# Low parts of five output chunks formed by accumulating DMAs, with seven pairs of weight buffers and biases added by DMA

## The chip, the cores and the metric

The kernel runs on the 8 cores of one Trainium2 chip, all with the same program; cores do not exchange data. The metric is the device time in microseconds (us) of the slowest core. A core has TensorE (PE), VectorE (DVE), ScalarE (ACT), GpSimd (POOL) and SyncE (SP, which here only issues DMAs).

## The reference

One pre-layer-norm transformer block in float32, cut to what matters (4 sequences of 512 tokens, D = 1024, 32 heads of 32):

```python
x = x + attn(layernorm(x))      # q, k, v = h @ W.T + b; causal softmax; out @ Wo.T + bo
h = layernorm(x)
# the second layer's weights are looked up: 4 (or 8) bits of qweight choose an entry of lut4 (or lut8)
y_l = einsum('bsi,oi->bso', h, dequant(qweight, lut4, 4))
y_h = einsum('bsi,oi->bso', h, dequant(qweight, lut8, 8))
x = x + where(norm(h) > 64, y_h, y_l) + bias
```

## The kernel before

Two cores share a sequence. Each makes keys and values for its 512 tokens and queries, output and second layer for its own 256 tokens (two tiles t of 128). Every float32 product is made of three matmuls on operands split into a high part (rounded to float32r) and a low part (value minus high): high*high, high*low, low*high.

**Weights come in 40 chunks of 128x1024**: 0 to 23 project q, k and v, 24 to 31 (`WO_CHUNK`) are the attention output's weights, one for each kt, and 32 to 39 (`F_CHUNK`) the second layer's, taken from `ffn_w`. A chunk n goes: SP loads it (`load_w`) to one of two raw buffers; ACT copies it to `w_hi` (`split_hi`); DVE or POOL subtracts to `w_lo` (`split_lo`, `by_vector(n)` says which); PE multiplies. There are `RING` = 3 pairs `w_hi`/`w_lo`, so the copy of chunk n waits until PE has used chunk n-3 (`w_used`). The raw data of chunks 29 to 31 has buffers of its own in `late`.

**Attention runs in slots.** Slot s = 0 to 31 handles head s; slots 32 to 36 finish. The order on each engine is written out by hand. In slot s PE issues scores(s+1), transposes the row maxima of head s (`fill`, L1171), does part of the projections (until slot 22), on even slots multiplies probabilities by values for a pair of heads (`attend`, L1158), and computes the transposed scores of head s (L1141 to L1144). DVE finds the maxima of head s+1 (L817), does a share of the table lookup that builds `ffn_w` (L832, L845), normalises a pair's output (`att`) or splits the transposed output of a group of four heads (`attT_lo`), and in slot 23 last of all the low part of the last keys (L807, `qk_lo_done`). POOL negates the maxima (L554), computes leaves of the lookup (L541) and subtracts some chunks. ACT copies the transposed maxima (`stack`, L712), computes leaves (L666), splits chunks (L640), copies the pair's output (`pair_out`, L730) and takes the exponentials (`probs`, L742).

**The attention output layer** is 16 steps `output_step(kt, t)` of six 128x512 matmuls, for kt = 0 to 7 and two tiles t. Tile 1 accumulates in the banks `q_ps`/`k_ps`, which the projections used before, tile 0 in `score_ps`, which the scores use until slot 31. Steps (0,1), (1,1), (2,1) stand at the end of slots 26, 28 and 30, the other 13 after slot 31. Then, for each tile, DVE adds the output to `x1` and takes mean and variance (`x1_statistics`), POOL computes 1/sqrt, DVE normalises (`x1_normalize`), PE transposes (`turn_x1`, L1312), ACT makes the high part and DVE the low one (`x1_lo`, L998), and the **second layer** follows with another 16 such steps (L1245). At the end DVE adds `x1` and SP stores.

`x1` (the residual) is loaded by SP in slot 23 (`load_late`), with rows of the two biases `bo` and `fbias` spread over all partitions; POOL adds `bo` in slots 28 and 30 (L620) and `fbias` near the end (L627).

## Time and profile before

| | |
|---|---|
| time, median of 3 runs | 321.04 us (320.51 to 321.9) |
| profiled execution: time, span of its slowest core | 322.91 us, 321.1 us (core 4) |
| spans of the cores | 314.4 to 321.1 us |
| busy, share of the span | PE 84%, DVE 72%, ACT 50%, POOL 45% |
| chain that ended last | PE 48%, DVE 15%, POOL 13%, issue 8%, ACT 7%, DMA 5% |

A busy PE includes the time in which its clock was granted at half rate. The chain of waits is followed back from the last instruction: it names at each moment the engine on which the end depended. Times below are microseconds from the start of core 4's span.

### The profile page before, as it was taken

What the parts mean: (1) busy time and instruction counts of PE and PEld (TensorE: products, weight loads), DVE (VectorE), ACT (ScalarE), POOL (GpSimd) and SP (SyncE); (2) the same over time, 40 slices, a digit from 0 to 9 for tenths busy, and PEclk for the clock granted to TensorE, in tenths of its full rate; (3) what the DMA queues carried; (4) which work ended last, traced back from release to release, by engine and by line L of the source; (5) the groups of instructions that cost most, each with busy time, mean ns of one, the idle gap of its engine ahead of it and who ended that gap; (6) DMA issues with size and microseconds to landing.
All of it is one profiled execution on the core that took longest, in us unless ns stands there. A gap on an engine that the chain in (4) does not pass through costs nothing.

```text
span 321.1 us, 4436 instructions; the slowest of 8 cores (314.4 to 321.1 us)
## 1 busy us (share of the span) xinstructions
PE 268.9 (84%) x1593; PEld 213.1 (66%) x1593; DVE 230.2 (72%) x301; ACT 160.0 (50%) x215; POOL 144.3 (45%) x169
## 2 busy tenths in 40 slices
PE   0487999999989899887997999796688869959992
PEld 0377887887877677675776778674465647737771
DVE  1568688979499977885759597959596677496441
ACT  1224741633854576725855687259326834343510
POOL 4555432552646665463264465452747620147000
PEclk9999999999999999979798999799778999987997
DMA  7888462002355164054262460541578000000012
GB/s 155 191 193 303 118 174 109 10 0 65 76 159 141 46 141 147 12 138 131 53 164 72 97 191 3 122 156 33 143 222 339 4 0 0 2 0 0 2 55 83
DMA packets 16538, 32.50 MB, mean 101 GB/s; under 512 B 7776, under 2 KB 7776, under 8 KB 16512
## 3 DMA queue, kind: packets, MB, share of 16 engines
q1 hardware_dynamic: 16352, 32.07, 35.6%
q8 instruction: 15, 0.25, 0.3%
q0 software_dynamic: 160, 0.10, 0.3%
q14 instruction: 11, 0.09, 0.1%
HBM read 21.67 MB, written 1.05 MB: 71 GB/s over the span
## 4 chain that ended last, share of the span: by engine, by line
PE 48%; DVE 15%; POOL 13%; issue 8%; ACT 7%; DMA 5%; SPq 2%; DVEq 0%; POOLq 0%; ACTq 0%
PE k_ps L1109 9%; PE score_ps L1245 6%; PE score_ps L1206 4%; PE st_ps L1206 3%; PE q_ps L1109 3%; POOL max_cols L554 3%; PE pv_ps L1158 3%; DMA ffn_w<-x 3%; DVE look L832 3%; PE q_ps L1245 2%; DVE ffn_w L832 2%; SPq L434 2%; POOL look L541 2%; DVE row_max L818 2%; POOL w_lo L390 2%
## 5 line engine op out<-in xcount | busy, mean ns | idle before, releaser
L541 POOL TENSOR_SCALAR look<-low_bit,lut_diff,lut 128x1024 f32<-128x1024 f32 x30 | 49.3, 1646 | 35.6 <-DVE low_bit L854 23.6
L554 POOL TENSOR_SCALAR max_cols<-row_max 128x2 fp32r<-128x2 f32 x32 | 29.6, 926 | 73.3 <-DVE row_max L818 73.0
L832 DVE COPY_PREDICATED look<-masks,look 128x1024 int32<-128x1024 uint16 x32 | 44.8, 1400 | 18.8 <-POOL look L541 18.6
L832 DVE COPY_PREDICATED ffn_w<-masks,look 128x1024 int32<-128x1024 uint16 x24 | 38.0, 1582 | 0.6
L640 ACT ACTIVATE w_hi<-w_raw 128x1024 fp32r<-128x1024 f32 x21 | 22.2, 1058 | 25.6 <-DMA w_raw<-w_chunks 19.2
L742 ACT ACTIVATE probs<-st_ps 128x768 f32<-128x768 f32 x32 | 25.9, 810 | 15.1 <-PE st_ps L1144 14.7
L666 ACT ACTIVATE look<-low_bit,lut,lut_diff 128x1024 f32<-128x1024 f32 x22 | 27.2, 1239 | 8.8 <-DVE ffn_w L832 8.5
L1109 PE MATMUL k_ps<-xT_hi,w_hi 128*128 128x512 f32 (+1 forms) x72 | 29.4, 408 | 1.3 <-POOL w_lo L390 1.3
L1158 PE MATMUL pv_ps<-probs,values 128*33 128x256 f32 (+1 forms) x256 | 25.4, 343 | 2.8 <-ACT probs L742 2.8
L1109 PE MATMUL k_ps<-xT_lo,w_hi 128*128 128x512 f32 (+1 forms) x72 | 27.4, 381 | 0.0
L1109 PE MATMUL k_ps<-xT_hi,w_lo 128*128 128x512 f32 (+1 forms) x72 | 27.2, 378 | 0.0
L845 DVE TENSOR_TENSOR masks<-words,places 128x1024 uint16<-128x1024 uint16 x32 | 27.0, 858 | 0.0
L712 ACT ACTIVATE stack<-tr_ps 4x256 fp32r<-4x256 f32 x32 | 12.1, 377 | 29.6 <-PE tr_ps L1171 29.3
L390 POOL TENSOR_TENSOR w_lo<-w_raw,w_hi 128x1024 fp32r<-128x1024 f32 x10 | 24.3, 2426 | 4.6 <-ACT w_hi L640 2.7
L817 DVE TENSOR_REDUCE row_max<-score_ps 128x1 f32<-128x256 f32 x32 | 13.3, 417 | 15.1 <-PE score_ps L1130 15.1
L1109 PE MATMUL q_ps<-xT_hi,w_hi 128*128 128x256 f32 x64 | 21.8, 340 | 2.2 <-DVE xT_lo L802 1.4
L1171 PE MATMUL tr_ps<-identr,max_cols 128*100 128x128 f32 x64 | 12.8, 285 | 12.4 <-POOL max_cols L556 5.6
L1158 PEld LDWEIGHTS pv_ps<-probs,values 128*33 128x33 f32 x256 | 13.9, 115 | 13.4 <-issue 3.4
L1141 PE MATMUL st_ps<-stack 100*128 100x128 f32 (+1 forms) x128 | 22.8, 303 | 0.0
L818 DVE TENSOR_REDUCE row_max<-score_ps 128x1 f32<-128x512 f32 x32 | 21.8, 682 | 0.0
L1109 PE MATMUL q_ps<-xT_hi,w_lo 128*128 128x256 f32 x64 | 19.6, 307 | 0.0
L1109 PE MATMUL q_ps<-xT_lo,w_hi 128*128 128x256 f32 x64 | 19.6, 306 | 0.0
(198 smaller groups left out, 687.8 us busy)
## 6 DMA issues: line engine op xcount, KB each, us to landing
w_raw<-w_chunks SPq DMA_DIRECT2D x21, 512.0 KB, 4.4
stack<-qk_parts SPq DMA_DIRECT2D x96, 96.0 KB, 2.2
early<-w_chunks SPq DMA_DIRECT2D x8, 512.0 KB, 6.6
ffn_w<-x SPq DMA_DIRECT2D x4, 512.0 KB, 5.1
late<-w_chunks SPq DMA_DIRECT2D x3, 512.0 KB, 13.5
late<-x SPq DMA_DIRECT2D x2, 512.0 KB, 6.9
out<-values SPq DMA_DIRECT2D x4, 256.0 KB, 3.2
words<-qweight SPq DMA_DIRECT2D x8, 64.0 KB, 3.8
```

The source lines that it names most:

```text
L390: eng.tensor_tensor(lo, raw, hi, ALU.subtract).then_inc(w_lo_done[by_vector(n)], 1)
L541: pool.tensor_scalar(look_buffer(o, LEAF_TO[j]).bitcast(F32), low_bit[:, :], lut_diff[:, o, j:j + 1], lut[:, o, 2 * j:2 * j + 1], ALU.mult ...
L554: pool.tensor_scalar(hi, row_max[par][:, :], -1.0, None, ALU.mult).then_inc(neg_max_hi, 1)
L666: act.activation(look_buffer(o, LEAF_TO[j]).bitcast(F32), low_bit[:, :], ACT.Identity, bias=lut[:, o, 2 * j:2 * j + 1], scale=lut_diff[:, ...
L742: act.activation(probs[s % PROBS][:, :], st_ps[:, 0:6 * P], ACT.Exp, scale=SCALE)\
L818: dve.tensor_reduce(row_max[par][:, 1:2], score_ps[:, 512:1024], AXIS.X, ALU.max).then_inc(max_done, 1)
L832: dve.copy_predicated(dst, masks[plane][:, :], src).then_inc(dq_done, 1)
L845: dve.tensor_tensor(masks[plane][:, :].rearrange("p (s h) -> p s h", s=SPAN), halves.unsqueeze(1).to_broadcast([P, SPAN, D // SPAN]), plac ...
L1109: return pe.matmul(proj_bank(n % 2)[:, t0:t1], w[:, kt * P:(kt + 1) * P], xt[:, kt, t0:t1], start=start, stop=(i == STEPS - 1 and t1 == (Q ...
L1141: pe.matmul(st_ps[:, at:at + QN - q0], ks[:, tile * P:(tile + 1) * P], qs[:, q0:QN], start=(at % 512 == 0), stop=False)
L1158: mm = pe.matmul(pv_ps[rows, q0:QN], values[:, tile, 2 * pair + place, :], probs[(2 * pair + place) % PROBS][:, at:at + QN - q0], start=(i ...
L1245: mm = pe.matmul(banks[OUT_BANKS[2 * t + half]], a[:, kt, tokens], w[:, half * 512:(half + 1) * 512], start=(kt == 0 and part == 0), stop= ...
```

## The change

**Chunks 27 to 31** (`by_dma`) are no longer subtracted by DVE. ACT writes the high part and then, in a second activation, the high part of the negated raw chunk to `w_lo`; POOL issues a DMA that adds the raw chunk to it (`accum_op=ALU.add`), and PE waits for that DMA (`w_added`). All of them pass through the two raw buffers now; a load waits for the accumulation that reads its buffer.

**Seven pairs** (`pair_home`) serve chunks from 24 on. Pairs 3 to 6 lie in tensors that are spent by then: `qk_parts`, two in `xT_hi`, one in `stack0`.

**The output steps** are in another order: tile 0 now has the banks `q_ps`/`k_ps` and its steps kt = 0 to 4 stand in slots 23, 25, 27, 29 and 31; eleven steps are left after slot 31. Tile 0 is complete four steps before tile 1. The second layer does tile 0's steps 0 to 6 first.

**The biases** are added to `x1` by accumulating DMAs from POOL's queue: `bo` in slots 30 and 32, `fbias` after the normalisation.

```diff
+PAIRS_LATE = RING + 4
+def pair_home(n):
+    return (n - WO_CHUNK) % PAIRS_LATE if n >= WO_CHUNK else n % RING
+def by_dma(n):
+    return WO_CHUNK + RING <= n < F_CHUNK
...
+        w_hi += [w_parts[:, 0], xT_pairs[0], xT_pairs[2], w_stack[:, 0]]
+        w_lo += [w_parts[:, 1], xT_pairs[1], xT_pairs[3], w_stack[:, 1]]
-        OUT_BANKS = (0, 1, 4, 5)
+        OUT_BANKS = (4, 5, 0, 1)
...
-                if s % 2 == 0 and n < WO_CHUNK + RING:
+                if s % 2 == 0:
                     load_w(n)
...
-                if s == slot_of_step(2 * GROUPS * STEPS - 1) + 1:
-                    load_late()
-            for n in range(WO_CHUNK + RING, RAW_LAST):
-                load_w(n)
+                if s in (HEADS - 6, HEADS - 4):
+                    load_late((s - HEADS + 6) // 2)
+            load_w(F_CHUNK - 1)
...
-                if n is not None and not by_vector(n):
+                if n is not None and by_dma(n):
+                    pool.wait_ge(w_hi_done, n + 1)
+                    pool.dma_start(w_lo[pair_home(n)], raw_chunk(n), accum_op=ALU.add)\
+                        .then_inc(w_added[n - WO_CHUNK - RING], 16)
+                elif n is not None and not by_vector(n):
                     split_lo(pool, n)
-                    pool.tensor_tensor(x1[t], x1[t], bo_all, ALU.add).then_inc(x_bias_done, 1)
+                    pool.dma_start(x1[t], bo.partition_broadcast(P), accum_op=ALU.add).then_inc(x_bias_done[t], 16)
...
-                pool.tensor_tensor(x1[t], x1[t], fb_all, ALU.add).then_inc(x1_kept, 1)
+                pool.dma_start(x1[t], fbias.partition_broadcast(P), accum_op=ALU.add).then_inc(x1_kept[t], 16)
...
+                    high = act.activation(w_hi[pair_home(n)], raw_chunk(n), ACT.Copy)
+                    if by_dma(n):
+                        high = act.activation(w_lo[pair_home(n)], raw_chunk(n), ACT.Copy, scale=-1.0)
+                    high.then_inc(w_hi_done, 1)
...
-            early = {HEADS - 2 * (RING - kt): (kt, OWN - 1) for kt in range(RING)}
-            early.update({HEADS + kt: (kt, 0) for kt in range(RING)})
+            early = {HEADS - 9: [(0, 0)], HEADS - 7: [(1, 0)], HEADS - 5: [(2, 0)], HEADS - 3: [(3, 0)],
+                     HEADS - 1: [(4, 0)], HEADS: [(0, 1)], HEADS + 1: [(5, 0), (1, 1)],
+                     HEADS + 3: [(2, 1), (6, 0)], HEADS + 4: [(3, 1)]}
```

PE at the end of slot 23 before (transposed scores of head 23, then the scores of head 25):

```order
L1143 MATMUL st_ps<-mask_kq,identb 128x128
L1144 MATMUL st_ps<-mask_kq,identb 128x128
L1127 MATMUL score_ps<-stack 128x256
L1128 MATMUL score_ps<-stack 128x512
L1129 MATMUL score_ps<-mask_qk,identb 128x128
L1130 MATMUL score_ps<-mask_qk,identb 128x128
```

and after:

```order
L1164 MATMUL st_ps<-mask_kq,identb 128x128
L1165 MATMUL st_ps<-mask_kq,identb 128x128
L1266 MATMUL q_ps<-w_hi,attT_hi 128x512
L1266 MATMUL q_ps<-w_lo,attT_hi 128x512
L1266 MATMUL q_ps<-w_hi,attT_lo 128x512
L1266 MATMUL k_ps<-w_hi,attT_hi 128x512
L1266 MATMUL k_ps<-w_lo,attT_hi 128x512
L1266 MATMUL k_ps<-w_hi,attT_lo 128x512
L1148 MATMUL score_ps<-stack 128x256
L1149 MATMUL score_ps<-stack 128x512
L1150 MATMUL score_ps<-mask_qk,identb 128x128
```

The six matmuls of step (0,0) now stand between the two, and the first of them waits for `qk_lo_done`, DVE's last instruction of slot 23.

ACT in slots 29 and 30 before (`pair_out` is the pair's output, `probs` the exponentials):

```order
L712 ACTIVATE stack<-tr_ps 4x256
L666 ACTIVATE look<-low_bit,lut,lut_diff 128x1024
L742 ACTIVATE probs<-st_ps 128x768
L712 ACTIVATE stack<-tr_ps 4x256
L666 ACTIVATE look<-low_bit,lut,lut_diff 128x1024
L730 ACTIVATE pair_out<-pv_ps 128x256
L742 ACTIVATE probs<-st_ps 128x768
```

and after:

```order
L738 ACTIVATE stack<-tr_ps 4x256
L692 ACTIVATE look<-low_bit,lut,lut_diff 128x1024
L768 ACTIVATE probs<-st_ps 128x768
L738 ACTIVATE stack<-tr_ps 4x256
L692 ACTIVATE look<-low_bit,lut,lut_diff 128x1024
L662 ACTIVATE xT_hi<-w_raw 128x1024
L665 ACTIVATE xT_hi<-w_raw 128x1024
L756 ACTIVATE pair_out<-pv_ps 128x256
L768 ACTIVATE probs<-st_ps 128x768
```

The two copies of chunk 29 (to `xT_hi`, which holds its pair) now stand ahead of `pair_out` and of slot 30's `probs`; slots 26 and 28 have the same for chunks 27 and 28. The copies before stood after slot 32.

POOL from slot 29 to its last work in the slots, before:

```order
L554 TENSOR_SCALAR max_cols<-row_max 128x2
L556 TENSOR_TENSOR max_cols<-row_max,max_cols 128x2
L554 TENSOR_SCALAR max_cols<-row_max 128x2
L556 TENSOR_TENSOR max_cols<-row_max,max_cols 128x2
L620 TENSOR_TENSOR late<-late 128x1024
L541 TENSOR_SCALAR look<-low_bit,lut_diff,lut 128x1024 x2
```

and after:

```order
L563 TENSOR_SCALAR max_cols<-row_max 128x2
L565 TENSOR_TENSOR max_cols<-row_max,max_cols 128x2
L625 DMA xT_hi<-w_raw 128x1024
L563 TENSOR_SCALAR max_cols<-row_max 128x2
L565 TENSOR_TENSOR max_cols<-row_max,max_cols 128x2
L633 DMA late<-bo 128x1024
L550 TENSOR_SCALAR look<-low_bit,lut_diff,lut 128x1024
L625 DMA xT_hi<-w_raw 128x1024
L550 TENSOR_SCALAR look<-low_bit,lut_diff,lut 128x1024
L633 DMA late<-bo 128x1024
L625 DMA w_stack<-w_raw 128x1024
L625 DMA w_lo<-w_raw 128x1024
```

The two additions of `bo` are gone, and six DMAs are issued between and after the leaves.

## Rows read from the trace of the kernel before

**Rows 1.** Chain of waits in time order: start us, duration us, what; slot 24.

```profile
220.97 0.38 ACT stack L712
...
221.38 1.24 ACT look L666
...
223.97 0.38 ACT attT_hi L735
```

**Rows 2.** Timeline of PE, end of slot 23: start, busy, line, shape, count.

```profile
218.80 0.22 PE L1144 MATMUL st_ps<-mask_kq,identb 128*128 128x128 bf16 x1
218.82 0.36 PE L1127 MATMUL score_ps<-stack 98*128 98x256 f32 x1
```

**Rows 3.** Timeline of DVE, slots 23, 28 and 29; brackets: idle before, releaser.

```profile
220.27 1.20 DVE L390 TENSOR_TENSOR w_lo<-w_raw,w_hi 128x1024 fp32r<-128x1024 f32 x1
221.40 0.73 DVE L807 SCALAR_TENSOR_TENSOR qk_parts<-k_ps,bias,qk_parts 128x512 fp32r<-128x512 f32 x1
...
241.84 0.42 DVE L817 TENSOR_REDUCE row_max<-score_ps 128x1 f32<-128x256 f32 x1 [1.51 <-PE score_ps L1130]
...
247.16 0.42 DVE L817 TENSOR_REDUCE row_max<-score_ps 128x1 f32<-128x256 f32 x1 [0.44 <-PE score_ps L1130]
```

**Rows 4.** Timeline of PE, first and last of slot 28's output step.

```profile
244.55 0.48 PE L1245 MATMUL q_ps<-w_hi,attT_hi 128*128 128x512 f32 x1
...
246.04 0.60 PE L1186 MATMUL tr_ps<-ident,ffn_w 128*128 128x128 f32 x4
```

**Rows 5.** Timeline of ACT, slots 28 to 32.

```profile
243.89 0.39 ACT L730 ACTIVATE pair_out<-pv_ps 128x256 f32<-128x256 f32 x1 [1.26 <-PE pv_ps L1158]
...
252.59 0.39 ACT L730 ACTIVATE pair_out<-pv_ps 128x256 f32<-128x256 f32 x1
...
255.13 0.38 ACT L712 ACTIVATE stack<-tr_ps 4x256 fp32r<-4x256 f32 x1 [1.10 <-PE tr_ps L1171]
...
256.81 0.81 ACT L742 ACTIVATE probs<-st_ps 128x768 f32<-128x768 f32 x1
...
261.81 1.06 ACT L640 ACTIVATE w_hi<-w_raw 128x1024 fp32r<-128x1024 f32 x1 [0.92 <-PE score_ps L1245]
```

**Rows 6.** Timeline of PE, slot 32, start and end of the second layer.

```profile
257.67 1.50 PE L1158 MATMUL pv_ps<-probs,values 128*33 128x256 f32 x16 [1.12 <-ACT probs L742]
...
284.05 1.09 PE L1312 MATMUL st_ps<-ident,look 128*128 128x128 f32 x8 [1.16 <-DVE look L796]
287.87 0.80 PE L1245 MATMUL score_ps<-w_hi,xT_lo 128*128 128x512 f32 x1 [2.73 <-DVE xT_lo L998]
...
314.80 0.39 PE L1245 MATMUL k_ps<-w_hi,xT_lo 128*128 128x512 f32 x1
```

**Rows 7.** Timeline of DVE between the two layers.

```profile
277.01 1.29 DVE L984 TENSOR_TENSOR late<-score_ps,late 128x512 f32<-128x512 f32 x2 [1.96 <-PE score_ps L1245]
...
282.81 1.18 DVE L796 TENSOR_SCALAR look<-late,ln_mv,ln_rs 128x1024 f32<-128x1024 f32 x1 [0.36 <-POOL ln_rs L536]
```

**Rows 8.** Windows: us, busy PE, PEld, DVE, ACT, POOL; granted clock, DMA share, GB/s.

```profile
288.00:294.00 6.00, 6.00 (x17) 4.55 (x18) 5.09 (x3) 0.00 (x0) 4.75 (x6) 0.52 0.00 0
294.00:315.00 21.00, 20.53 (x90) 15.77 (x88) 9.63 (x15) 8.46 (x11) 2.36 (x1) 1.00 0.08 27
```

**Rows 9.** DMA issues: engine, count, KB each, median us to landing.

```profile
w_raw<-w_chunks SPq DMA_DIRECT2D x21, 512.0 KB, 4.4
stack<-qk_parts SPq DMA_DIRECT2D x96, 96.0 KB, 2.2
...
stack<-rows POOLq DMA_DIRECT2D x2, 48.0 KB, 7.6
```

**Rows 10.** Instructions of line 572: POOL's time in issuing a DMA, min/median/max ns.

```profile
L572 POOL DMA_DIRECT2D stack<-rows x2: 577/690/804, 2.2 to 3.0; - x2
```

**Rows 11.** Timeline of POOL, slots 27 and 30, the same operation.

```profile
238.74 0.58 POOL L554 TENSOR_SCALAR max_cols<-row_max 128x2 fp32r<-128x2 f32 x1 [0.97 <-DVE row_max L818]
...
252.06 1.17 POOL L554 TENSOR_SCALAR max_cols<-row_max 128x2 fp32r<-128x2 f32 x1 [2.93 <-DVE row_max L818]
```

178 lines of the change are left out of this document (89 added, 89 removed).

## The prediction, made before the changed kernel ran

> **What bounds the kernel now.** Read the chain of waits first: PE has 48% of it, so more than half of the end depends on others. In the slots the chain goes from engine to engine. In slot 24 it runs over ACT's copy of the transposed maxima, its lookup leaf and `attT_hi` [rows 1], and DVE waits again and again for PE's scores [rows 3]. So a slot lasts as long as a round through PE, DVE, POOL and ACT, and work put into that round counts even on an engine that is half idle. The timeline of PE shows the other kind of stretch: from slot 32's attend at 257.67 (call this moment S) to the first matmul of the second layer at 287.87, 30.2 us, PE works nearly without pause, except for waits of 1.16 and 2.73 us between the layers [rows 6]. Last come the windows: from 288 to 294 us, right after those waits, PE's clock was granted at 0.52, close to the lower of its two levels (1.2 GHz), and from 294 to 315 at 1.00, the upper one of 2.4 GHz [rows 8].
>
> **Part 1: step (0,0) in slot 23.** It needs the banks `q_ps` and `k_ps`, and so DVE's low part of the last keys. DVE does that last in its slot, at 221.40 plus 0.73, so at 222.1 [rows 3]. PE's last matmul of slot 23 begins at 218.80 and the scores of head 25 follow at 218.82 [rows 2]. After the change PE waits from 219.0 to 222.2. A step takes 244.55 to 246.04, 1.5 us, or 1.4 once six matmuls follow one another without a gap [rows 4]; I use 1.4. So the scores start at 223.6 instead of 218.8, and with them everything that PE has queued behind: the transpose of the maxima, attend, st. ACT's copy of the maxima goes from 220.97 to about 224.5, 3.6 us later, and the leaf, chunk 26's copy and `attT_hi` behind it [rows 1] come as much later. About 0.8 us comes back, since DVE's copy into `ffn_w` and POOL's leaf no longer meet there (an estimate). **Slots from 24 on: +2.8 us.**
>
> **Part 2: slots 26 to 31.** Two things enter the round. Step (2,0) stands at the end of slot 27 and (3,0) of slot 29, each ahead of scores for which DVE waits: it was idle 1.51 us for those of head 29 [rows 3], so 1.4 us goes through. And ACT gets two copies of 1.06 us [rows 5] ahead of `pair_out` in slots 26, 28 and 30. In slot 28 it waited 1.26 us there, in slot 30 nothing [rows 5]; in slot 26, where all engines wait for POOL, I take the copies as hidden. Followed through: slot 27's step 1.4; slot 28's pair 2.1 less 1.26, 0.8; less DVE's pause of 0.44 ahead of the next maxima [rows 3]; slot 29's step 1.4; slot 30's pair 2.1; less ACT's wait of 1.10 for the maxima of slot 31 [rows 5]. That is 1.4+0.8-0.4+1.4+2.1-1.1 = 4.2 us at the exponentials of head 31, which began at 256.81 and which S follows. **S: +4.2 us.** Lower bound: 2.1, slot 30's pair alone, if the steps hide in PE's waits. Upper bound: 2.8 for the steps and all six copies, 6.4 us, less 1.26, 7.9. I take the walk along the queues, since it names the place of each. The steps that stood in slots 26, 28 and 30 go away, but DVE was busy when their scores came. POOL's two additions go too; they lay beside the round, because S depended on ACT.
>
> **Part 3: from S to the second layer.** PE has to do attend (1.5), seven steps (0,1), (5,0), (1,1), (2,1), (6,0), (3,1), (7,0) of 1.4, and transposes and waits for DVE of 2.1, an estimate from 257.67 to the gap-free run of steps: tile 0 is done at S+13.4. From there DVE's adds and statistics and POOL's square root took from 277.01 to the normalisation at 282.81, 5.8 us [rows 7]. To that come 0.1 of handing over ahead and 0.3 for the two splits that DVE now does in between, 1.2 for the normalisation [rows 7], and, estimated from the 1.09 us of eight transposes [rows 6] and the sizes of the copies, 0.9 until the first half is transposed, 1.2 on ACT and 0.7 on DVE: 10.2 us. PE has tile 1's last four steps (5.6) and the two weight transposes beside it, some 7.5 us, and `turn_x1`, so it still waits a little over 1 us. The second layer starts at S+13.4+10.2 = S+23.6, before S+30.2. **-6.6 us.** Of these 2.8 are the two steps fewer after S, the rest mostly the two waits of [rows 6].
>
> **Part 4: the accumulating DMAs.** No row shows one. Let L be the time from POOL's issue to PE's permission. Two raw buffers make a chain: DMA 29, then load 31 into the buffer that it read, ACT's two copies, DMA 31. DMA 29 is issued in slot 31, after a DMA for `bo` and a leaf, at about S-2.7; it lands at S-2.7+L; load 31 takes 4.4 [rows 9], the copies 2.1, DMA 31 again L. So chunk 31 is ready at S+3.9+2L (with 0.1 for handing over), and PE wants it for (7,0) at S+12.0. The wait is 2L-8.1 if L is over 4.05. The nearest rows: POOL needed 0.69 us to issue a DMA [rows 10]; SP's plain load of 512 KB landed in 4.4, copies inside SBUF of 96 KB in 2.2, and POOL's own of 48 KB, issued beside the first loads, in 7.6 [rows 9]. Bounds 2.2 and 7.6. I take 4.4+0.7 = 5.1, the row of the same size. **+2.1 us.** The DMAs of chunks 27 and 28 have over 7 us, those of the biases over 10, so they cost only POOL's 0.7 each, and POOL's queue holds nothing urgent behind them but leaves.
>
> POOL's row for one and the same two-column operation is 0.58 us alone and 1.17 beside DVE's predicated copies [rows 11]: something that DVE does holds POOL up. The Trainium skill, SBUF — State Buffer (SBUF: two separate sides), says that a DVE operation in a two-port mode locks GpSimd out and thereby stops it from writing the descriptors of its own DMAs. That would lengthen L where DVE looks up, in slots 31 to 34. The skill's DMA: Bandwidth & Descriptors (Anatomy of one DMA) gives on the other side 2.0 us plus the bytes at 436 GB/s for a DMA from GpSimd, an estimate of 3.2 us for 512 KB; then part 4 would be nothing and the sum +0.1.
>
> **Part 5: the second layer.** Before, it took from 287.87 to 315.2, 27.3 us [rows 6]: sixteen steps of 1.4 (22.4), transposes 1.1, 6 us at 0.52 of the clock, of which 2.9 are lost [rows 8], and 0.9 of small pauses and the last matmul's own end. Tile 1's normalised rows are now wanted only after seven steps of tile 0; DVE and POOL need about 11 us from S+23.5, and these steps with `turn_x1` take 11.0, so no wait. Of the small pauses one before tile 1 goes: **-0.3 us**. The stretch at 0.52 I leave as it is, because PE still waits more than 1 us before it. If it went, 2.9 us more would be gained. The additions of `fbias` on POOL end long before the last ones on DVE in both kernels, so they cost nothing.
>
> **Sum.** 2.8+4.2-6.6+2.1-0.3 = +2.2 us on the profiled execution's 322.9, so 325.1. The median is 1.9 below that execution: 321.0+2.2 = 323.2 us.
>
> **Rival A, the tail wins.** The walk in part 2 sums delays that may partly overlap. With its lower bound of 2.1 and L under 4.05 the sum is 2.8+2.1-6.6-0.3 = -2.0: 319.0 us; without the half clock after 288 also 316.1. For it: part 3 is plain counting of steps and waits on PE, and POOL gives up two additions of 128x1024. Against it: ACT stood in the chain of waits in the very slots into which the copies go.
>
> **Rival B, the DMA chain decides.** If an accumulation needs as long as POOL's row, 7.6, the wait at (7,0) is 7.1 instead of 2.1, and the kernel comes to 328.2 us. It decides from L of about 4 on, and each further microsecond costs two. For it: reading two sources and the row of 7.6; against it: that row stems from the busiest time of the queues, and here nothing else is loaded.
>
> **Rival C, a balance.** With L near 4 and part 2 near 4, the sum is 0 to +0.5: 321.3 us, not to be told from before.
>
> **Chances.** The forecast with its neighbourhood (322 to 326) 0.42, rival A 0.32, rival B 0.13, rival C 0.13. A measurement can tell about 0.5%, 1.6 us, from no change. Faster by more: rival A and a little, 0.33; within: C and the lower edge of the forecast, 0.21; slower: 0.46. The range from 317.0 to 328.0 takes in most of A and all but the end of B.
>
> **What would show it.** In slot 23 the timeline of PE must show a wait of some 3 us for DVE's low part of the last keys ahead of the first `q_ps<-w_hi,attT_hi`; the exponentials of head 31 must come some 7 us later (part 1 and 2); the first matmul of the second layer must follow S after 23.6 us plus the wait for chunk 31 (part 3), which the row for step (7,0) shows as a wait for a DMA of 2 us (part 4). If S moves by less than 4 us, part 2 is wrong; if the wait at (7,0) is nothing or over 5, part 4 is. The forecast fails most likely on L or on the slots absorbing ACT's copies.

## The result and the profile after

The changed kernel takes 328.33 us (327.75 to 329.1, 4 runs) against 321.47 us of the kernel before in the same comparison: ratio 1.0207, 95% interval 1.0171 to 1.0242. It is slower by 6.9 us; 2.2 were predicted, and the time lies just outside the range. The profiled execution takes 328.11 us; its slowest core is core 3 with a span of 326.3. The chip has a second, slower state in some executions; ratios and intervals here leave those executions out, while the medians in us include them.

To say where the time went, I read four marks from the timeline of PE on every core: the end of the projections, S (slot 32's attend), the first matmul of the second layer and its last. The table has the medians over the eight cores of each profiled execution. Medians of stages do not add up exactly to those of the ends, and before the change the slots alone take 40.3 to 43.8 us, depending on the core. Each version has one such execution.

| stage, us | before | after | difference | predicted |
|---|---|---|---|---|
| slots: projections' end to S | 42.1 | 52.9 | +10.8 | +7.0 |
| S to the second layer | 29.7 | 27.7 | -2.0 | -4.5 |
| second layer | 27.2 | 24.3 | -2.9 | -0.3 |

The page of the kernel after, its busy times and its chain of waits by engine:

```profile
PE 266.6 (82%) x1593; PEld 211.0 (65%) x1593; DVE 221.9 (68%) x296; ACT 163.4 (50%) x220; POOL 144.4 (44%) x174
...
PE 38%; DVE 18%; POOL 14%; issue 9%; DMA 9%; ACT 8%; SPq 3%; DVEq 0%; POOLq 0%; ACTq 0%
```

DVE has less to do (72% before), DMA stands in the chain with 9% instead of 5%, and PE with 38% instead of 48%: the end depends more on waits between engines.

PE of the kernel after, core 3, end of slot 23, slot 24 and, from 243.14, step (2,0) in slot 27 (start, duration, engine, line, operation; idle time ahead in brackets); it answers to [rows 2]:

```profile
217.14 0.22 PE L1165 MATMUL st_ps<-mask_kq,identb 128*128 128x128 bf16 x1
220.45 0.77 PE L1266 MATMUL q_ps<-w_hi,attT_hi 128*128 128x512 f32 x1 [3.09 <-issue]
...
223.14 0.41 PE L1148 MATMUL score_ps<-stack 98*128 98x256 f32 x1
...
224.49 2.42 PE L1179 MATMUL pv_ps<-probs,values 128*33 128x256 f32 x16
...
243.14 0.78 PE L1266 MATMUL q_ps<-w_hi,attT_hi 128*128 128x512 f32 x1
...
245.85 1.06 PE L1207 MATMUL tr_ps<-ident,ffn_w 128*128 128x128 f32 x4
```

DVE of the same core, its last instructions of slot 23; they answer to [rows 3]:

```profile
218.47 1.21 DVE L405 TENSOR_TENSOR w_lo<-w_raw,w_hi 128x1024 fp32r<-128x1024 f32 x1
219.60 0.75 DVE L834 SCALAR_TENSOR_TENSOR qk_parts<-k_ps,bias,qk_parts 128x512 fp32r<-128x512 f32 x1
```

The first matmul of step (0,0) starts at 220.45, when DVE's low part of the last keys ends (219.60 plus 0.75): the wait foreseen in part 1, 3.09 us. What was not foreseen is what follows the wait: the step takes from 220.45 to 223.14, 2.7 us instead of 1.4, and attend 2.42 instead of 1.50. Step (2,0), with no wait directly ahead of it, also takes 2.7 us, from 243.14 to 245.85.

The windows of the same core (PE, PEld, DVE, ACT and POOL busy, granted clock, DMA share, GB/s):

```profile
240.00:250.00 10.00, 8.69 (x48) 6.87 (x48) 4.78 (x10) 3.74 (x6) 5.79 (x8) 0.66 0.44 100
250.00:260.00 10.00, 7.20 (x35) 5.67 (x33) 4.48 (x9) 6.03 (x9) 1.67 (x3) 0.69 0.44 113
...
288.00:294.00 6.00, 5.49 (x28) 4.26 (x27) 4.69 (x6) 4.81 (x6) 3.09 (x6) 1.00 0.00 0
```

From 240 to 260 us, where steps (2,0) and (3,0) run, the clock was granted at 0.66 and 0.69; on core 4 of the kernel before it was 1.00 from 244 to 260. But just ahead of that, in slot 27, into which step (2,0) was to go, it was low before the change too (same columns, core 4):

```profile
236.00:244.00 8.00, 6.46 (x45) 4.73 (x43) 5.88 (x11) 2.27 (x5) 5.81 (x9) 0.79 0.81 265
```

From 288 to 294, where [rows 8] have 0.52, it is now 1.00.

PE after S, rows with a wait ahead of them; the last two answer to [rows 6]:

```profile
271.34 0.70 PE L1266 MATMUL q_ps<-xT_hi,attT_hi 128*128 128x512 f32 x2 [0.17 <-DMA xT_hi<-w_raw]
279.23 0.70 PE L1266 MATMUL q_ps<-w_stack,attT_hi 128*128 128x512 f32 x2 [3.47 <-DMA w_stack<-w_raw]
283.71 0.47 PE L1266 MATMUL q_ps<-w_hi,attT_hi 128*128 128x512 f32 x1 [1.21 <-DMA w_lo<-w_raw]
...
293.20 1.09 PE L1333 MATMUL st_ps<-ident,look 128*128 128x128 f32 x8 [0.51 <-DVE look L823]
295.86 0.49 PE L1266 MATMUL q_ps<-w_hi,x1T 128*128 128x512 f32 x1 [1.57 <-DVE x1T L1019]
```

Two waits stand for accumulating DMAs, at step (6,0) with 3.47 and at (7,0) with 1.21; the prediction had only the second. Between the layers PE waits 0.51 and 1.57 instead of 1.16 and 2.73, and the second layer runs at a granted clock of 1.00 from its start.

ACT and POOL around the last two chunks, first ACT (line 665 is the negated copy):

```profile
269.97 1.05 ACT L662 ACTIVATE w_stack<-w_raw 128x1024 fp32r<-128x1024 f32 x1
...
276.73 1.06 ACT L662 ACTIVATE w_hi<-w_raw 128x1024 fp32r<-128x1024 f32 x1 [4.76 <-DMA w_raw<-w_chunks]
277.69 1.04 ACT L665 ACTIVATE w_lo<-w_raw 128x1024 fp32r<-128x1024 f32 x1
```

then POOL's issues of the accumulations of chunks 29, 30 and 31:

```profile
265.31 1.21 POOL L625 DMA_DIRECT2D xT_hi<-w_raw  x1
...
272.26 0.86 POOL L625 DMA_DIRECT2D w_stack<-w_raw  x1 [3.02 <-ACT w_stack L665]
...
279.02 0.86 POOL L625 DMA_DIRECT2D w_lo<-w_raw  x1 [5.90 <-ACT w_lo L665]
```

and SP's issue of the load of chunk 31:

```profile
271.23 0.33 SPq L433 DMA_DIRECT2D w_raw<-w_chunks  x1
```

The chain of part 4 is there link by link: DMA 29 is issued at 265.31, load 31 at 271.23, ACT gets the raw data of chunk 31 at 276.73 and copies twice, DMA 31 is issued at 279.02 and PE goes on at 283.71. Chunk 30 is another matter. Its load was issued at 259.57, so its raw data lay ready long before 269.97, and ACT did not wait for it: the copies stand behind slot 32's `pair_out` and `attT_hi` in ACT's order. DMA 30 is then issued at 272.26, and it took 6.8 us to land. The landing times, from the list of DMA issues on core 3 (KB each, us to landing), answer to [rows 9]:

```profile
w_raw<-w_chunks SPq DMA_DIRECT2D x24, 512.0 KB, 4.0
...
xT_hi<-w_raw POOLq DMA_DIRECT2D x2, 512.0 KB, 5.2
late<-bo POOLq DMA_DIRECT2D x2, 512.0 KB, 5.9
late<-fbias POOLq DMA_DIRECT2D x2, 512.0 KB, 6.2
...
w_stack<-w_raw POOLq DMA_DIRECT2D x1, 512.0 KB, 6.8
w_lo<-w_raw POOLq DMA_DIRECT2D x1, 512.0 KB, 4.6
```

My L of 5.1 was of the right size, except for DMA 30. By the Trainium skill, DMA: Bandwidth & Descriptors (Anatomy of one DMA), I had estimated 3.2 us for 512 KB, with which part 4's sum has no wait at all; the accumulating DMAs measured on this core took 4.6 to 6.8 us, so here the trace decides.

### The profile page after: what moved, and what is told of

The parts are those of the page before. It is cut to its first block, busy times and chain, and to the rows that moved or that the text cites. A ratio compares the mean times of both kernels' runs of the same rounds, so it can differ in the third digit from the quotient of the medians.

```text
span 326.3 us, 4439 instructions; the slowest of 8 cores (320.7 to 326.3 us)
## 1 busy us (share of the span) xinstructions
PE 266.6 (82%) x1593; PEld 211.0 (65%) x1593; DVE 221.9 (68%) x296; ACT 163.4 (50%) x220; POOL 144.4 (44%) x174
## 4 chain that ended last, share of the span: by engine, by line
PE 38%; DVE 18%; POOL 14%; issue 9%; DMA 9%; ACT 8%; SPq 3%; DVEq 0%; POOLq 0%; ACTq 0%
PE k_ps L1130 9%; PE score_ps L1266 3%; POOL look L550 3%; POOL max_cols L563 3%; DVE look L859 3%; PE q_ps L1130 3%; DMA ffn_w<-x 3%; DMA w_raw<-w_chunks 3%; SPq L449 3%; DVE ffn_w L859 3%; DVE row_max L845 2%; PE q_ps L1266 2%; PE pv_ps L1179 2%; POOL w_lo L405 2%; PE k_ps L1266 2%
## 5 line engine op out<-in xcount | busy, mean ns | idle before, releaser
L550 POOL TENSOR_SCALAR look<-low_bit,lut_diff,lut 128x1024 f32<-128x1024 f32 x30 | 50.9, 1703 | 35.4 <-DVE low_bit L881 24.2
L563 POOL TENSOR_SCALAR max_cols<-row_max 128x2 fp32r<-128x2 f32 x32 | 28.9, 902 | 81.0 <-DVE row_max L845 81.0
L859 DVE COPY_PREDICATED look<-masks,look 128x1024 int32<-128x1024 uint16 x32 | 45.0, 1407 | 17.4 <-POOL look L550 17.3
L662 ACT ACTIVATE w_hi<-w_raw 128x1024 fp32r<-128x1024 f32 x20 | 21.2, 1059 | 23.7 <-DMA w_raw<-w_chunks 19.8
L692 ACT ACTIVATE look<-low_bit,lut,lut_diff 128x1024 f32<-128x1024 f32 x22 | 27.3, 1239 | 9.0 <-DVE ffn_w L859 8.9
L1130 PE MATMUL k_ps<-xT_lo,w_hi 128*128 128x512 f32 (+1 forms) x72 | 27.3, 379 | 0.0
L1130 PE MATMUL k_ps<-xT_hi,w_lo 128*128 128x512 f32 (+1 forms) x72 | 27.3, 379 | 0.0
L405 POOL TENSOR_TENSOR w_lo<-w_raw,w_hi 128x1024 fp32r<-128x1024 f32 x10 | 24.3, 2429 | 4.6 <-ACT w_hi L662 2.7
L872 DVE TENSOR_TENSOR masks<-words,places 128x1024 uint16<-128x1024 uint16 x32 | 25.2, 804 | 0.0
L1130 PE MATMUL q_ps<-xT_hi,w_hi 128*128 128x256 f32 x64 | 20.9, 327 | 2.2 <-DVE xT_lo L829 1.4
L1162 PE MATMUL st_ps<-stack 100*128 100x128 f32 (+1 forms) x128 | 22.0, 296 | 0.0
L1130 PE MATMUL q_ps<-xT_lo,w_hi 128*128 128x256 f32 x64 | 18.8, 294 | 0.0
L1130 PE MATMUL q_ps<-xT_hi,w_lo 128*128 128x256 f32 x64 | 18.7, 293 | 0.0
```

Of the source, the lines that this page charges most:

```text
L405: eng.tensor_tensor(lo, raw, hi, ALU.subtract).then_inc(w_lo_done[by_vector(n)], 1)
L550: pool.tensor_scalar(look_buffer(o, LEAF_TO[j]).bitcast(F32), low_bit[:, :], lut_diff[:, o, j:j + 1], lut[:, o, 2 * j:2 * j + 1], ALU.mult ...
L563: pool.tensor_scalar(hi, row_max[par][:, :], -1.0, None, ALU.mult).then_inc(neg_max_hi, 1)
L692: act.activation(look_buffer(o, LEAF_TO[j]).bitcast(F32), low_bit[:, :], ACT.Identity, bias=lut[:, o, 2 * j:2 * j + 1], scale=lut_diff[:, ...
L859: dve.copy_predicated(dst, masks[plane][:, :], src).then_inc(dq_done, 1)
L872: dve.tensor_tensor(masks[plane][:, :].rearrange("p (s h) -> p s h", s=SPAN), halves.unsqueeze(1).to_broadcast([P, SPAN, D // SPAN]), plac ...
```

## The experiments

All ratios below are to the kernel before, run on the same chip in the same comparison, where its median was 322.2 to 323.1 us; the kernel after stands at 1.0207. Not all comparisons were made on the same chip, and for e9, e11 and e12, whose intervals are wide, the ratio is 0.3 to 0.6% below the quotient of the two medians. Where the text gives stages, they are medians over the cores, as in the table above, of one execution each.

| version | us | ratio (95% interval) | slots | S to 2nd layer | 2nd layer |
|---|---|---|---|---|---|
| after | 328.33 | 1.0207 (1.0171 to 1.0242) | 52.9 | 27.7 | 24.3 |
| e1: step (0,0) in slot 24 | 325.49 | 1.0091 (1.0056 to 1.0127) | 49.0 | 27.3 | 24.6 |
| e2: low parts by DVE | 323.39 | 1.0012 (0.9983 to 1.0041) | 51.0 | 24.2 | 24.2 |
| e3: two more raw buffers | 326.11 | 1.0101 (1.0048 to 1.0155) | 53.0 | 24.6 | 24.2 |
| e4: after with filler in slot 23 | 328.81 | 1.019 (1.013 to 1.025) | 49.6 | 27.6 | 24.5 |
| e5: e1 and e2 | 316.75 | 0.9843 (0.9792 to 0.9895) | 45.8 | 24.2 | 24.3 |
| e6: e5, steps in even slots | 315.73 | 0.981 (0.9752 to 0.9868) | 43.8 | 24.4 | 24.3 |
| e7: e1 and e3 | 321.69 | 0.9991 (0.9966 to 1.0016) | 49.1 | 24.5 | 24.3 |
| e8: before with filler | 323.21 | 1.0019 (0.9994 to 1.0043) | 43.4 | 29.3 | 27.9 |
| e9: e5 with second copies | 321.58 | 0.9893 (0.9733 to 1.0053) | 49.1 | 23.4 | 24.3 |
| e10: e6, biases by POOL | 325.06 | 1.0054 (1.0006 to 1.0102) | 43.1 | 29.1 | 28.2 |
| e11: e6, three steps in slots | 315.95 | 0.9748 (0.9653 to 0.9842) | 43.3 | 24.2 | 24.5 |
| e12: e6, (4,0) in slot 31 | 316.63 | 0.9761 (0.9671 to 0.9851) | 43.9 | 24.2 | 24.3 |
| e13: before, biases by DMA | 319.54 | 0.9887 (0.9831 to 0.9944) | 40.7 | 28.8 | 26.2 |
| e14: e13 with filler | 318.69 | 0.9866 (0.9814 to 0.9919) | 41.2 | 28.9 | 24.8 |
| e15: e12, chunks 24, 26 by DVE | 313.64 | 0.9705 (0.9661 to 0.975) | 41.5 | 24.2 | 24.8 |

Where in the slots the time goes is told by ACT's copies of the transposed maxima (`stack`), one in each slot. The second table has the time from the start of that copy in one slot to its start in another, in us, medians over the cores; S is slot 32's attend. From the end of the projections to slot 23's copy it is 1.0 to 1.7 us in every version.

| version | slot 23 to 24 | 24 to 26 | 26 to 27 | 27 to 28 | 28 to S |
|---|---|---|---|---|---|
| before | 3.4 | 9.2 | 8.2 | 3.7 | 16.1 |
| after | 8.6 | 8.1 | 8.5 | 6.7 | 20.0 |
| e1: step (0,0) in slot 24 | 3.4 | 9.4 | 8.1 | 6.7 | 19.7 |
| e2: low parts by DVE | 8.7 | 8.1 | 8.5 | 6.7 | 17.9 |
| e4: filler in slot 23 | 7.0 | 8.1 | 8.5 | 6.1 | 18.8 |
| e5: e1 and e2 | 3.4 | 9.0 | 8.5 | 6.6 | 17.2 |
| e9: e5 with second copies | 3.4 | 9.7 | 8.0 | 6.7 | 20.0 |
| e6: e5, steps in even slots | 3.4 | 9.1 | 8.5 | 4.3 | 17.4 |
| e12: e6, (4,0) in slot 31 | 3.4 | 9.0 | 8.5 | 4.3 | 17.4 |
| e15: e12, chunks 24, 26 by DVE | 3.4 | 9.1 | 7.2 | 3.9 | 16.7 |

### Is it the wait of slot 23?

```diff
-            early = {HEADS - 9: [(0, 0)], HEADS - 7: [(1, 0)], HEADS - 5: [(2, 0)], HEADS - 3: [(3, 0)],
+            early = {HEADS - 8: [(0, 0)], HEADS - 7: [(1, 0)], HEADS - 5: [(2, 0)], HEADS - 3: [(3, 0)],
```

> The changed kernel with one edit: step (0,0) stands at the end of slot 24 instead of slot 23. Theory 1 (the wait for the last keys' low part in slot 23, 3.1 us, and the half clock after it set the loss): the stretch from the end of the projections to the last attend, 52.9 us in the changed kernel (median over the cores) and 42.1 in the one before, falls to 47 to 49, and the time to 323 to 325 us. Rival (the copies on ACT and the steps in slots 27 and 29 carry the loss, slot 23's wait would be made up elsewhere): the stretch stays over 51 and the time over 326.5.

The slots get 3.9 us shorter, more than part 1's 2.8. One slot later DVE has long written the last keys, so PE has no such wait. With two more raw buffers in both (e3 and e7, below) the same edit gives 53.0 to 49.1, again 3.9. The second table has the place: slot 23 to 24 goes back from 8.6 to 3.4 us, of which 1.3 returns as the step in slot 24 (24 to 26). Why more than part 1 had? The half clock behind the wait was my candidate, and filler matmuls that nobody reads, put into the wait, were to show it:

```diff
+                    if s == HEADS - 9:
+                        for _ in range(14):
+                            pe.matmul(pv_ps[:, QN:QN + P], ident[:, :], ident[:, :], start=True, stop=True)
                     for step in early.get(s, []):
                         output_step(*step)
```

> The changed kernel with 14 transposes of the identity into unused columns of pv_ps on PE during the wait of slot 23 (about 2.7 us of work that nobody reads). Theory 1 (PE's clock is granted at half after a wait of 3 us; step (0,0) took 2.7 us instead of 1.4 and the attend behind it 2.4 instead of 1.5): with the filler both run at the full clock, and the time falls by 2 us, to 326. Rival (the clock falls there for another reason): the step still takes 2.7 us, time 328 to 329.

The kernel with filler, PE of core 3 at the same place:

```profile
217.25 3.34 PE L1317 MATMUL pv_ps<-ident 128*128 128x128 f32 x28
220.52 0.47 PE L1266 MATMUL q_ps<-w_hi,attT_hi 128*128 128x512 f32 x1
...
221.99 0.28 PE L1148 MATMUL score_ps<-stack 98*128 98x256 f32 x1
...
222.75 1.50 PE L1179 MATMUL pv_ps<-probs,values 128*33 128x256 f32 x16
```

Now the step takes 1.5 us and attend 1.50, with the wait still there: the half clock does follow from the idle time. Slot 23 to 24 falls from 8.6 to 7.0, so the half clock was worth 1.7 us there, and the wait with the step the 3.6 that part 1 had counted. Later slots get shorter too, the median of all slots falls to 49.6, but unevenly: by core they took 49.1 to 52.6, and on one core the stretch from S took 30.9. In the time no gain can be seen (1.019 against 1.0207); the intervals overlap and leave room for one of 1.7 us, so what the filler is worth for the whole kernel stays open. Not having the wait did pay (e1).

### The two halves of the accumulating DMAs

e2 lets DVE subtract again and drops the negated copies and the DMAs of the chunks, keeping pairs, order and biases:

```diff
-    return V_CHUNK <= n < SLOT_CHUNK - 2 or n >= WO_CHUNK + RING + 2 or n > V_CHUNK and n % 2 == 1
+    return V_CHUNK <= n < SLOT_CHUNK - 2 or n >= WO_CHUNK + RING or n > V_CHUNK and n % 2 == 1
 def by_dma(n):
-    return WO_CHUNK + RING <= n < F_CHUNK
+    return False
```

> The changed kernel with the low parts of chunks 27 to 31 subtracted by DVE again: no second copy on ACT, no accumulating DMA for chunks; pairs, order of steps and bias DMAs stay. Theory 1: the waits for DMAs at steps (6,0) and (7,0), together 4.7 us on the slowest core, go, and ACT's three second copies leave the slots (about 2 us), while DVE gets 1.2 us in slots 27, 29 and 31: 322 to 324 us. Rival (DVE's 1.2 us in each of three slots cost as much as ACT's copies saved, and the DMA waits were hidden by other waits): 326 to 329 us.

Ratio 1.0012 instead of 1.0207: the accumulating DMAs of the chunks cost 1.9% together. Some 3.5 us go behind S (27.7 to 24.2) and 1.9 in the slots. e3 keeps them and takes only the buffer chain away: chunks 29 and 31 get raw buffers of their own, so their loads wait for no accumulation (that of chunk 30 still does, but it is early enough):

```diff
 def raw_home(n):
+    if n in (F_CHUNK - 3, F_CHUNK - 1):
+        return RAW_RING + V_RAWS + (n == F_CHUNK - 1)
     return RAW_RING
...
-        late = nc.alloc_sbuf_tensor_at("late", [P, OWN * D], F32, offset=late_base)
+        late = nc.alloc_sbuf_tensor_at("late", [P, (OWN + 2) * D], F32, offset=late_base)
```

> The changed kernel with two more raw buffers (in room that is free by then), so that the loads of chunks 29 and 31 wait for no accumulation. Theory 1 (the wait at (6,0) hangs on ACT's late copies in slot 32 and one accumulation, only that at (7,0) on the chain of buffers): the wait at (7,0), 1.2 us, goes, the one at (6,0), 3.5 us, stays: 326.5 to 328 us. Rival (the chain of two raw buffers sets both waits): 323.5 to 325 us.

The stretch from S falls from 27.7 to 24.6, the slots stay at 53.0. PE of core 3 after S in this version:

```profile
272.69 0.70 PE L1269 MATMUL q_ps<-xT_hi,attT_hi 128*128 128x512 f32 x2 [0.31 <-DMA xT_hi<-late]
278.26 0.70 PE L1269 MATMUL q_ps<-w_stack,attT_hi 128*128 128x512 f32 x2 [1.14 <-DMA w_stack<-w_raw]
```

and DMA 30 there, its issue and, from the list of DMA issues, its time to landing:

```profile
273.46 0.86 POOL L628 DMA_DIRECT2D w_stack<-w_raw  x1 [3.02 <-ACT w_stack L668]
...
w_stack<-w_raw POOLq DMA_DIRECT2D x1, 512.0 KB, 4.7
```

The wait at (7,0) is gone, on every core: it was part 4's chain of two buffers. The wait at (6,0) is down from 3.47 to 1.14, and not because DMA 30 starts earlier: in both versions it is issued 4.6 us behind S. It lands in 4.7 us instead of 6.8. In the kernel after, load 31 was under way beside it (issued at 271.23, its data used from 276.73), and the cores of that one execution fall in line: where load 31 came 4.2 to 4.5 us after DMA 30's issue, DMA 30 took 6.5 to 6.8, where it came 2.1 to 3.0 us after it, 4.8 to 5.6. So, as far as these figures show, the chain lengthened that DMA by putting load 31 beside it. The 1.14 that is left, and the 4.6 us until the issue, come from ACT's order in slot 32 and from one accumulation, which is what e3's theory had said of the whole wait.

What is lost in the slots was tried from the faster side. e5 joins e1 and e2, e7 joins e1 and e3:

> Both single edits at once: step (0,0) in slot 24, and the low parts of chunks 27 to 31 by VectorE. Theory (the losses lie in different places and add): the slots are as long as with the step in slot 24 alone or a little shorter, 47.5 to 49.0 us from the projections to slot 32's attend, the stretch to the second layer stays at 24.2; together 319.5 to 321 us on this chip, ratio to before 0.989 to 0.994. Rival (the gain of VectorE's subtractions in the slots was the clock recovering by chance, or subtractions and the later step meet on VectorE): slots 49 to 51, ratio 0.996 to 1.002.

> Step (0,0) in slot 24 and two more raw buffers, accumulating DMAs kept. Theory: the gains of the two edits (about 3.2 and 2.7 us of 329) add: 322.5 to 324 us here, ratio 0.998 to 1.003; slots 49.0, stretch to the second layer 24.5. Rival (the DMA chain now ends nearer to its use because the slots are shorter, so the wait comes back): stretch to the second layer 26 to 27.5, ratio 1.005 to 1.009.

e5 is 1.6% faster than the kernel before, more than its theory had; the two losses lay in different places and the gains even add to a little more (slots 45.8). e7 reaches 0.9991, with 49.1 us of slots: its expectation held. The 3.3 us of slots between them must be mostly ACT's second copies or POOL's issuing. e9 is e5 with the copies alone, whose result DVE overwrites:

```diff
-                    if by_dma(n):
+                    if WO_CHUNK + RING <= n < F_CHUNK:
                         high = act.activation(w_lo[pair_home(n)], raw_chunk(n), ACT.Copy, scale=-1.0)
```

> The version with step (0,0) in slot 24 and VectorE's subtractions, and in addition the negated second copies of chunks 27 to 31 on ScalarE, whose result VectorE then overwrites. Theory (between that version, 45.8 us of slots and ratio 0.984, and the one with accumulating DMAs, 49.1 us and 0.999, the loss is ScalarE's second copies of 1.06 us in the round): slots 48 to 49.5, ratio 0.992 to 0.997. Rival (it is GpSimd's issuing of DMAs, 0.9 to 1.3 us each ahead of its maxima and leaves): slots 45.8 to 46.5, ratio 0.984 to 0.987.

Slots 49.1, as in e7, so POOL's issuing cost nothing that can be seen. (The ratio's interval is wide, 0.9733 to 1.0053; the stages carry this.) Not all of the 3.3 us is the copies', though. The second table shows 0.7 of it between slots 24 and 26, ahead of the first second copy. From slot 26 on, e5 takes 32.3 us (median over the cores) and e9 34.4; between the kernel after and e2, 34.9 and 33.0. Both pairs say 2.0 to 2.1 us for the copies, and they say where. In slot 26 the second copy costs nothing (8.5 without, 8.0 with it). ACT of core 4 in e9:

```profile
233.02 1.06 ACT L662 ACTIVATE w_parts<-w_raw 128x1024 fp32r<-128x1024 f32 x1 [2.63 <-DMA w_raw<-w_chunks]
```

ACT gets the raw chunk late and has to copy twice from there, but the next round hangs on POOL's maxima. PE ahead of the transposes of slot 27, first in e5, then in e9 (core 4 in both):

```profile
232.10 0.56 PE L1192 MATMUL tr_ps<-identr,max_cols 128*100 128x128 f32 x2 [1.85 <-POOL max_cols L565]
```

```profile
237.40 0.56 PE L1192 MATMUL tr_ps<-identr,max_cols 128*100 128x128 f32 x2 [1.85 <-POOL max_cols L565]
```

So slot 26's copies were hidden, as the prediction had taken them. In slot 28 they are not: PE waits there for `attT_lo`, which follows ACT's `attT_hi`, and that stands behind the copies. Again e5, then e9:

```profile
242.29 0.66 PE L1207 MATMUL tr_ps<-ident,ffn_w 128*128 128x128 f32 x4 [0.55 <-DVE attT_lo L988]
```

```profile
248.49 0.66 PE L1207 MATMUL tr_ps<-ident,ffn_w 128*128 128x128 f32 x4 [1.46 <-DVE attT_lo L988]
```

That is 0.9 us, nearly the whole copy; slots 29 to 31 add the rest.

### Odd or even slots

```diff
-            early = {HEADS - 8: [(0, 0)], HEADS - 7: [(1, 0)], HEADS - 5: [(2, 0)], HEADS - 3: [(3, 0)],
-                     HEADS - 1: [(4, 0)], HEADS: [(0, 1)],
+            early = {HEADS - 8: [(0, 0)], HEADS - 6: [(1, 0)], HEADS - 4: [(2, 0)], HEADS - 2: [(3, 0)],
+                     HEADS: [(4, 0), (0, 1)],
```

> As the version with step (0,0) in slot 24 and VectorE's subtractions, but steps (1,0), (2,0), (3,0), (4,0) at the end of slots 26, 28, 30, 32 instead of 25, 27, 29, 31. Theory (a step ahead of scores for which VectorE already waits goes through in full, at half clock even 2.7 us; at the end of an even slot VectorE is still busy): slots shorter by 2 to 4 us, the stretch after slot 32's attend longer by 1.4 for step (4,0): net 0.6 to 2.6 us faster than that version. Rival (PE's work costs the same in either slot): slots shorter by 1.4 at most, net equal within 0.5 us.

The slots get 2.0 us shorter and the stretch after S hardly longer (0.2), so TensorE had room in slots 32 and 33 for (4,0). The whole gain lies from slot 27 to 28 (6.6 to 4.3), where step (2,0) no longer stands. In the total, e6 and e5 differ by 0.3% within their intervals; the stages show the gain, the times do not prove it. Two variants of the distribution, e11 by this edit and e12 with (4,0) in slot 31:

```diff
-            early = {HEADS - 8: [(0, 0)], HEADS - 6: [(1, 0)], HEADS - 4: [(2, 0)], HEADS - 2: [(3, 0)],
-                     HEADS: [(4, 0), (0, 1)],
+            early = {HEADS - 6: [(0, 0)], HEADS - 4: [(1, 0)], HEADS - 2: [(2, 0)], HEADS - 1: [(3, 0)],
+                     HEADS: [(4, 0), (0, 1)],
```

> The version with the steps in even slots, but (0,0), (1,0), (2,0) in slots 26, 28, 30, as in the kernel before, (3,0) in 31 and (4,0) in 32. Theory (in slots each step costs its 1.4 us or more even at the end of an even slot, and behind the last scores it costs 1.4 too): slots 42.5 to 43.8, ratio 0.979 to 0.983. Rival (the even slots have room for three steps but not for four): slots 41 to 42.4, and the stretch to the second layer still 24.4: ratio 0.973 to 0.977.

> The version with the steps in even slots, but (4,0) in slot 31 instead of 32. If TensorE waits in slot 32 or 33 anyway, no change: ratio 0.981 within 0.002. If each step after slot 31 counts, 1.4 us faster: 0.976 to 0.978.

Slots of 43.3 and 43.9 and stretches of 24.2: neither differs from e6 by more than the intervals. Among these three ways of spreading the steps no difference can be seen.

### The biases, which I had priced at nothing

e10 undoes the bias part alone, on e6. SP loads the rows of both biases again (not shown):

```diff
-                    pool.dma_start(x1[t], bo.partition_broadcast(P), accum_op=ALU.add).then_inc(x_bias_done[t], 16)
+                    pool.tensor_tensor(x1[t], x1[t], late[:, 2 * D:3 * D], ALU.add).then_inc(x_bias_done[t], 1)
...
-                pool.dma_start(x1[t], fbias.partition_broadcast(P), accum_op=ALU.add).then_inc(x1_kept[t], 16)
+                pool.tensor_tensor(x1[t], x1[t], late[:, 3 * D:4 * D], ALU.add).then_inc(x1_kept[t], 1)
```

> The version with the steps in even slots, and the biases added by GpSimd's tensor_tensor as in the kernel before, from rows that SyncE loads. Theory (the bias DMAs lie beside the round and cost nothing): slots 43.8 within 0.5, ratio 0.981 within 0.003. Rival A (GpSimd's additions of 128x1024 delay its maxima in slots 30 and 32 and share VectorE's port): slots 1 to 2 us longer, ratio 0.984 to 0.988. Rival B (issuing the bias DMAs costs GpSimd more than adding): 1 us faster, 0.977.

None of the three held: 0.981 becomes 1.0054, and not in the slots. The stretch from S gets 4.7 us longer and the second layer 3.9. DVE of core 3 in e10 (line 863 is the lookup's predicated copy, 827 the normalisation):

```profile
261.40 3.45 DVE L863 COPY_PREDICATED look<-masks,look 128x1024 int32<-128x1024 uint16 x1 [1.00 <-POOL look L554]
...
294.00 3.21 DVE L827 TENSOR_SCALAR look<-late,ln_mv,ln_rs 128x1024 f32<-128x1024 f32 x1 [1.55 <-POOL ln_rs L549]
```

and POOL of the same core (lines 637 and 644 are the additions):

```profile
261.28 2.42 POOL L637 TENSOR_TENSOR late<-late 128x1024 f32<-128x1024 f32 x1
...
293.91 2.40 POOL L644 TENSOR_TENSOR late<-late 128x1024 f32<-128x1024 f32 x1
```

Each time POOL starts its addition about 0.1 us ahead of DVE, and DVE's instruction, of 1.3 and 1.2 us elsewhere, ends 0.9 to 1.15 us after POOL's, as if it did its work only when POOL was done. The two are 4.1 us longer together; the granted clock of this core fell too, to 0.72 from 266 to 272 and 0.77 from 284 to 290 us, and how the rest of the 8.6 us divides was not measured. Now the same pair can be seen in the kernel before. DVE, core 4:

```profile
289.85 3.21 DVE L796 TENSOR_SCALAR look<-late,ln_mv,ln_rs 128x1024 f32<-128x1024 f32 x1 [0.91 <-POOL ln_rs L536]
```

and POOL:

```profile
289.77 2.37 POOL L627 TENSOR_TENSOR late<-late 128x1024 f32<-128x1024 f32 x1
```

DVE's normalisation of tile 1 took 3.21 us there, that of tile 0 1.18. The Trainium skill, SBUF — State Buffer (SBUF: two separate sides), states this as an exclusive lock: of a GpSimd instruction and a VectorE one that needs the shared port pair, the one that starts first holds it for its whole length and the other is blocked. These rows agree; I had drawn from that section only that DVE may hold up POOL.

Why, then, was the wait not to be seen on PE before? e8 puts filler (nobody reads it) into the two waits between the layers of the kernel before:

```diff
+            def busy(count):
+                for _ in range(count):
+                    pe.matmul(pv_ps[:, QN:QN + P], ident[:, :], ident[:, :], start=True, stop=True)
+            busy(4)
             turn_x1(0)
+            busy(10)
```

> The kernel before, with 4 matmuls of 128x128 that nobody reads ahead of the transposes of the normalised rows of tile 0, and 10 behind them, in the waits of 1.16 and 2.73 us. Theory (the clock at 0.52 after 288 us follows from these waits, and 2.9 us hang on it): the second layer takes 24.2 to 24.6 us instead of 27.2, its start is 0 to 0.5 us later; ratio 0.990 to 0.993. Rival (the clock falls there whatever TensorE does, or falls elsewhere instead): second layer 27 us, ratio 0.999 to 1.003.

The expectation fell. The clock behind the filler is full, but no time is gained. PE of core 4 in e8:

```profile
290.62 0.40 PE L1245 MATMUL score_ps<-w_hi,xT_lo 128*128 128x512 f32 x1
292.93 0.66 PE L1312 MATMUL pv_ps<-ident,look 128*128 128x128 f32 x4 [1.91 <-DVE look L796]
...
294.57 0.63 PE L1245 MATMUL score_ps<-w_lo,xT_lo 128*128 128x512 f32 x1
```

The two steps are through at 291.0 and PE waits 1.91 us for tile 1's normalised rows, the ones held up by POOL; then it runs at half clock after all (0.63 for a matmul). In the kernel before, half clock filled just the time in which DVE was blocked. So both causes might have to be taken away. e13 is the kernel before with the bias part alone (SP's loads of the two rows go with it; the two changes were not separated), e14 the same with the filler:

```diff
-                    pool.tensor_tensor(x1[t], x1[t], bo_all, ALU.add).then_inc(x_bias_done, 1)
+                    pool.dma_start(x1[t], bo.partition_broadcast(P), accum_op=ALU.add).then_inc(x_bias_done[t], 16)
...
-                pool.tensor_tensor(x1[t], x1[t], fb_all, ALU.add).then_inc(x1_kept, 1)
+                pool.dma_start(x1[t], fbias.partition_broadcast(P), accum_op=ALU.add).then_inc(x1_kept[t], 16)
```

> The kernel before with one part of the change alone: the four additions of biases on GpSimd become accumulating DMAs. Theory (GpSimd's addition of 128x1024 beside VectorE's normalisation of tile 1 makes that take 3.2 us instead of 1.2): VectorE's row of 3.2 us becomes 1.2, but the rows of tile 1 are wanted after two steps of tile 0, which in the kernel before run at half clock and hide the wait: second layer 27.2 to 27.5 as before, slots up to 1 us shorter; ratio 0.995 to 1.001. Rival (the collision is what the 2.9 us of the second layer hang on): second layer 24.3 to 25.3, ratio 0.990 to 0.994.

> The same with the 14 filler matmuls of the earlier experiment (nobody reads them) in the waits ahead of the second layer. Theory (half clock and the late rows of tile 1 each hide the other, and only both together give): tile 1's rows come 2 us earlier, TensorE waits there 0 to 0.5 us instead of 1.91, the clock stays at 1.00: second layer 25.0 to 26.2 us, ratio 0.990 to 0.996. Rival (clock or collision alone decide): as with the bias DMAs alone.

DVE of core 4 in e13:

```profile
285.65 1.20 DVE L794 TENSOR_SCALAR look<-late,ln_mv,ln_rs 128x1024 f32<-128x1024 f32 x1 [0.63 <-POOL ln_rs L534]
```

The normalisation takes 1.20, and the kernel before gets 1.1% faster by this part alone (0.9887). The stretch from S gets 0.9 and the second layer 1.0 us shorter. The slots' 1.4 is not shown: in both versions the cores fall into two groups, of 40 to 41 and of 43 to 44 us, and the means over the cores differ by 0.4. The second layer's 26.2 lies between what the theory and the rival had, and the ratio is below both. With the filler the second layer falls to 24.8, a little below the 25.0 to 26.2 of e14's theory and near the 24.3 of the kernel after; the same filler alone had left it at 27.9 (e8). So each cause hides the other in this stage, although in the total e13 and e14 cannot be told apart.

### A version that beats both

If POOL's additions are that dear, so may be its subtractions of chunks 24 and 26:

```diff
-    return V_CHUNK <= n < SLOT_CHUNK - 2 or n >= WO_CHUNK + RING or n > V_CHUNK and n % 2 == 1
+    return V_CHUNK <= n < SLOT_CHUNK - 2 or n >= WO_CHUNK or n > V_CHUNK and n % 2 == 1
```

> The version with (4,0) in slot 31 and the other early steps in even slots, but the low parts of chunks 24 and 26 by VectorE (1.22 us) instead of GpSimd (2.4 us). If GpSimd's subtractions hold VectorE up by 2 us each as the bias additions do, the slots become 1 to 2 us shorter: ratio 0.970 to 0.973. If they lie in VectorE's idle time, VectorE gets 2.4 us more work: slots 0 to 1.5 us longer, 0.976 to 0.981.

It has the lowest time of all, 313.64 us, ratio 0.9705 (0.9661 to 0.975): 3.0% faster than the kernel before. Its interval overlaps that of e12; that it beats e12 rests on the slots, which are 2.4 us shorter. But the reason is another than that of the biases. POOL of core 2 in e12:

```profile
227.08 2.36 POOL L405 TENSOR_TENSOR w_lo<-w_raw,w_hi 128x1024 fp32r<-128x1024 f32 x1
229.43 1.20 POOL L550 TENSOR_SCALAR look<-low_bit,lut_diff,lut 128x1024 f32<-128x1024 f32 x1
```

and DVE there:

```profile
230.72 1.31 DVE L859 COPY_PREDICATED look<-masks,look 128x1024 int32<-128x1024 uint16 x1 [3.53 <-POOL look L550]
```

DVE is not blocked but idle: it waits 3.53 us for the leaf that stands behind the subtraction in POOL's queue. The same instruction in e15, core 2 again:

```profile
226.41 1.31 DVE L859 COPY_PREDICATED look<-masks,look 128x1024 int32<-128x1024 uint16 x1 [1.20 <-POOL look L550]
```

The wait is 2.3 us shorter, the length of one subtraction on POOL, and DVE gives 1.2 of it back for its own. That fits the 1.3 us by which slot 26 to 27 shortens (8.5 to 7.2); the rest of the 2.4 lies in slots 27 and 28 and was not traced. So e15 ran faster, at this place, for a reason that neither of its two expectations names.

## Why the prediction was wrong

**Part 1 (+2.8): the wait was right, the sum too small.** The wait of 3.1 us for DVE's low part of the last keys came as described. ACT's copy of the maxima came at 224.60, where 224.5 was predicted, but that is luck: core 3 was through with slot 23 at 217.14, 1.7 us earlier than core 4 before the change (218.80), so the copy came 1.8 us later than described. By the second table slot 23 to 24 grew by 5.3 us instead of 3.6; 1.0 came back by slot 26, where 0.8 was estimated. The missing term is the half clock behind the wait: with filler the growth is 3.6 (e4).

**Part 2 (+4.2): the step that failed most.** From slot 26 to S the kernel after takes 34.9 us, before 28.2: +6.8, within the upper bound of 7.9. By the versions it divides into the second copies on ACT, 2.0 (e2); odd instead of even slots, 2.1 (e5 to e6), all of it from slot 27 to 28; 0.7 that e5 gains on e2 by step (0,0) alone; and 2.0 between the kernel before and e6, which has as many steps in this stretch but also the first copies and the subtractions of chunks 27 to 29. The walk had the copies, first and second together, at 0.8-0.4+2.1-1.1 = 1.4, and slot 26's as hidden, which they were. What it had wrong is that ACT's waits would absorb a good part of slot 28's and 30's, and that the two steps cost 1.4 each: they were priced at full clock, and (2,0) took 2.7 on the slowest core. The trace of the kernel before could have said so: its own step in slot 26 took 2.35 us on core 4, from 233.85 to 236.20, and the clock was granted at 0.79 from 236 to 244.

**Part 3 (-6.6): nearly right.** Without waits for DMAs the stretch from S is 24.2 us (e2), where 23.6 was counted. Against the median of 29.7 before, that is -5.5; the 30.2 I had started from is that of core 4, and the other cores took 29.1 to 30.2. Part of this gain, 0.9, is that of the biases (e13).

**Part 4 (+2.1): mechanism right, size off.** The accumulations cost 3.1 (e3) to 3.5 us (e2) behind S. The chain to (7,0) came as described, with 1.2 us of wait behind the other one. The term left out is the wait at (6,0), 3.5 us on the slowest core: chunk 30 has no line in the sum. Its DMA is issued only 4.6 us behind S, since its copies stand behind slot 32's work on ACT, and it took 6.8 us beside load 31 instead of the 5.1 of L.

**Part 5 (-0.3): the sentence that failed is the last one,** that the additions of `fbias` cost nothing because they end before their result is needed. They cost by blocking DVE beside them. Measured -2.9, and the half clock went too. That this is the 2.9 that the prediction named for the case that the half clock goes is luck: e8 shows that full clock alone gives nothing, since the two causes covered each other.

**Sum.** 10.8-2.0-2.9 = +5.9 from the stages and +6.9 from the times, against +2.2: parts 1 and 2 together were 3.8 too low, 3 and 4 2.5, and part 5 gave 2.6 of it back. Rival A, the tail wins, is what e5 and e6 made of it, by leaving the accumulations away; rival B gave the right time, 328.2, by luck: it put 7.1 us of wait at (7,0), where 1.2 was, and L was 4.6 to 6.8 and not 7.6; rival C did not come about.

## What to carry to other kernels

Work added to an idle engine is priced slot by slot, by what the others wait for there: ACT's second copy cost nothing in slot 26, where the next round hung on GpSimd, and 0.9 of its 1.04 us in slot 28, where TensorE waited for what stood behind it. A step on TensorE is priced at the clock of the place where it will stand. An operation on GpSimd of 2.4 us is priced by what VectorE does beside it and by what stands behind it in GpSimd's queue, not by when its result is wanted. And a stretch at half clock may be filling the time of another wait: before it is counted as a gain, fill the idle time ahead of it and see what comes to light.

## What was not expected of the hardware

- A GpSimd addition of 128x1024 (2.4 us) beside a VectorE instruction that started 0.1 us later made it 3.2 to 3.45 us long instead of 1.2 to 1.3, for a normalisation and for a predicated copy.
- Accumulating DMAs of 512 KB inside SBUF landed in 4.6 to 6.8 us, the longest with a load of 512 KB beside it; those with a row of biases spread over the partitions in 5.9 and 6.2 (medians of two). GpSimd needs 0.86 to 1.31 us to issue one, more than the 0.58 to 0.80 of [rows 10].
- After an idle time of 3.1 us TensorE's matmuls of 128x512 followed at 0.43 us from start to start, with the clock granted at 0.50 from 220 to 226 us, the lower level of 1.2 GHz; when filler had kept it busy they followed at 0.23, the upper of 2.4.
